# A state-space block with a feed-forward half: which engine makes u, sums over states and multiplies by C

### What is the reference?

```python
Br, Cr = _rope(_rmsnorm(B_raw + B_bias, B_norm_w), ...), _rope(_rmsnorm(C_raw + C_bias, C_norm_w), ...)
dA = exp(A * dt[..., None])
Bx = Br[:, :, None, :] * x_path[..., None]
u = (1 - lam) * dt * dA * Bx_prev + lam * dt * Bx
def step(h, inp):                      # over time
    dA_, u_, C_ = inp
    h = dA_ * h + u_
    return (h, sum(h * C_[:, None, :], axis=-1))
y = (scan(step) + x_path * D) * silu(z)
x = x + layernorm(y @ W_out.T)         # attention half, on layernorm(x)
x = x + layernorm(ffn(layernorm(x)))   # 256 -> 1024 -> 256, gelu, two layer norms
```

### What does the change do?

u of pair 7 alone comes from PE, that of pair 3 from POOL. The totals over the states (of the squares, and of B*C) are two reductions on DVE instead of trees of additions on POOL. -mean*rstd of two layer norms is made by ACT, and the hidden half's mean is squared by ACT straight from PSUM. Ten pairs of h*C in a chunk are on DVE instead of nine. All step tables are new (here the main ones of the pairs; `FILLS`, `ACT_AT` and the others changed in nearly every entry).

```diff
-DVE_PAIRS = ((2,), (1, 5), (3, 4, 6), (1, 3, 6))
+DVE_PAIRS = ((3, 4), (1, 6), (1, 2, 5, 6), (1, 6))
...
-    PE_PAIRS = (NP // 2 - 1, NP - 1)
-    N_PE = len(PE_PAIRS)
+    PE_PAIR = NP - 1
...
 POOL_AT = {
-    "bc": -17, "scale_bc": -12, "angles": -12, "rope": -9,
+    "bc": -16, "scale_bc": -10, "angles": -10, "rope": -9,
 }
...
-                if i + 1 in PE_PAIRS and live(now):
-                    make_u_pe(now, m, i + 1)
+                if i == PE_PAIR - 1 and live(now):
+                    make_u_pe(now, m)
...
# scalar_program, factors()
+                w.wait_ge(s_rstd[of], c + 1)
+                step(e.activation(nmr2[:, 0, :], rstd2[:, :], ACT.Identity, scale=-1.0))
+                after_step()
+                for j in range(NJ):
+                    ins = e.activation(nmr2[:, 1, j:j + 1], mv2[:, j, 0:1], ACT.Identity, scale=nmr2[:, 0, j:j + 1])
+                ins.then_inc(s_nmr[of], 1)
...
# scalar_program, hidden_factors()
-                step(e.activation(nmr2[:, 0, sl], mv2[:, sl, 0], ACT.Square))
+                for j in range(2):
+                    ins = e.activation(nmr2[:, 0, 2 * half + j:2 * half + j + 1],
+                                       psum_f[use[f"dn{half}{'ab'[j]}", c][0]][:, DM:DM + 1], ACT.Square)
+                step(ins)
...
-                for a in range(2 * N_PE):
+                for a in range(2):
                     for c in due(s, ACT_AT[f"diag{a}"]):
                         make_diagonals(c, a)
...
# vector_program
-            def mean_factors(of, c):
...
+            def sum_squares(c):
+
+                w.wait_ge(s_bc_sq, c + 1)
+                w.wait_ge(s_rms, c)
+                e.tensor_reduce(ms[:, :, :], bc_sq[:, :, :, :].rearrange("p j n a -> p j a n"), AX, ALU.add
+                                ).then_inc(s_ms, 1)
+
+            def sum_products(c):
+
+                w.wait_ge(s_rows, c + 1)
+                w.wait_ge(s_static, 1)
+                if c:
+                    wait_full(w, "ncs", c - 1)
+                e.tensor_reduce(ncb[:, 1:NJ + 1], bc_sq[:, :, :, 0], AX, ALU.add, negate=True).then_inc(s_ncb, 1)
...
# gpsimd_program
             def make_u(p):
                 c, m, i = p // STEPS, p // NP % KE, p % NP
-                if i in PE_PAIRS:
+                if i == PE_PAIR:
                     return
...
-                w.wait_ge(s_rms, c)
-                n = NS // 2
-                while n > 1:
-                    step(e.tensor_tensor(bc_sq[:, :, 0:n, :], bc_sq[:, :, 0:n, :], bc_sq[:, :, n:2 * n, :], ALU.add))
-                    after_step()
-                    n //= 2
-                e.tensor_tensor(ms[:, :, :], bc_sq[:, :, 0, :], bc_sq[:, :, 1, :], ALU.add).then_inc(s_ms, 1)
...
-                sum_states(cb[:, :].unsqueeze(2), lambda lo, hi: bc_sq[:, :, lo:hi, 0])
...
-                e.tensor_scalar(ncb[:, 1:NJ + 1], cb[:, :], -1.0, None, ALU.mult).then_inc(s_rows, 1)
+                w.wait_ge(s_ms, c + 1)
+                e.tensor_tensor(bc_sq[:, :, :, 0], made[:, :, :, 0], made[:, :, :, 1], ALU.mult).then_inc(s_rows, 1)
```

More of the change, by code:

```diff
@@ L20 @@
 SCAN_TABLE = "natural_log_exp_and_others"
-DVE_PAIRS = ((2,), (1, 5), (3, 4, 6), (1, 3, 6))
+DVE_PAIRS = ((3, 4), (1, 6), (1, 2, 5, 6), (1, 6))
 FILLS = (
[4 rows of a table removed]
-    ("px3", -19, 3), ("prep_w", -20, 2), ("prep_bias", -11, 3), ("prep_mean", 3, 3), ("r34", -18, 3), ("dtp", -16, 1),
[4 rows of a table removed]
[4 rows of a table added]
+    ("px3", -20, 1), ("prep_w", -20, 2), ("prep_bias", -9, 3), ("prep_mean", 0, 3), ("r34", -17, 0), ("dtp", -16, 0),
[4 rows of a table added]
 )
@@ L43 @@
 PE_AT = {
-    "dn0": (54, 54, 54), "dn1": (63, 63, 65), "sq0": 55, "sq1": 66,
+    "dn0": (54, 54, 54), "dn1": (63, 64, 65), "sq0": 56, "sq1": 65,
 }
 ACT_AT = {
-    "ssm_rows": -18, "fac_x": -24, "fac_bc": -15, "fac_attn": 45, "fac_ffn": 45, "fac_hid0": 57, "fac_hid1": 67,
-    "fac_last0": 58, "fac_last1": 68, "norm_x": -23, "move_x": -22, "silu_x": -19, "lam": -10, "turned": -13,
[4 rows of a table removed]
+    "ssm_rows": -17, "fac_x": -23, "fac_bc": -12, "fac_attn": 42, "fac_ffn": 44, "fac_hid0": 58, "fac_hid1": 67,
+    "fac_last0": 58, "fac_last1": 69, "norm_x": -23, "move_x": -22, "silu_x": -18, "lam": -12, "turned": -13,
[4 rows of a table added]
 }
 DVE_AT = {
-    "nmr_x": -24, "nmr_ffn": 46, "x_stats": -26, "ssm": -16, "sums": -12, "cum": -12, "lambda": -7, "w0": -3,
-    "q0": -3, "w1": 5, "q1": 6, "w2": 6, "q2": 8, "w3": 15, "q3": 16, "blast": 24, "attn_sum": 45, "hid0": 57,
-    "hid_out0": 58, "hid1": 67, "hid_out1": 68, "last_sum0": 60, "last_sum1": 69,
+    "x_stats": -24, "ssm": -15, "squares": -12, "cb": -7, "sums": -11, "cum": -11, "lambda": -7, "w0": -6, "q0": -4,
+    "w1": -1, "q1": -1, "w2": 8, "q2": 8, "w3": 18, "q3": 19, "blast": 24, "attn_sum": 43, "hid0": 58, "hid_out0": 58,
+    "hid1": 67, "hid_out1": 69, "last_sum0": 59, "last_sum1": 70,
 }
 POOL_AT = {
-    "bc": -17, "scale_bc": -12, "angles": -12, "rope": -9,
+    "bc": -16, "scale_bc": -10, "angles": -10, "rope": -9,
 }
@@ L65 @@
 SP_AT = {
-    "x": -26, "rows": -12, "pieces": -12, "blast": 18, "res": 47, "out": 75,
+    "x": -19, "rows": 1, "pieces": 1, "blast": 28, "res": 54, "out": 81,
 }
@@ L173, in block_kernel @@
         bc_sq = sb("bc_sq", [P, NJ, NS, 2])
-        cb = sb("cb", [P, NJ])
         ms = sb("ms", [P, NJ, 2])
@@ L190, in block_kernel @@
         b_last = sb("b_last", [P, NS])
-        b_cols = sb("b_cols", [P, NJ, 2 * N_PE])
+        b_cols = sb("b_cols", [P, NJ, 2])
         rows_sb = sb("rows_sb", [NSSM, TC])
@@ L249, in block_kernel @@
         s_lam, s_ang, s_sin = semaphore("s_lam"), semaphore("s_ang"), semaphore("s_sin")
-        s_bc, s_rows, s_bcols, s_diag = semaphore("s_bc"), semaphore("s_rows"), semaphore("s_bcols"), semaphore("s_diag")
+        s_bc, s_bc_sq, s_ncb = semaphore("s_bc"), semaphore("s_bc_sq"), semaphore("s_ncb")
+        s_rows, s_bcols, s_diag = semaphore("s_rows"), semaphore("s_bcols"), semaphore("s_diag")
         s_blast = semaphore("s_blast")
@@ L347, in block_kernel @@
             state_done.append((s_state, n_state))
[L349 to L355, removed]
         def live(c):
@@ L419, in load_piece @@
                     w.wait_ge(*p_done[k * NP + j])
-                    if j in PE_PAIRS:
-                        w.wait_ge(s_u_pe, u_by_pe(k, j))
-                    else:
-                        w.wait_ge(s_u, u_by_pool(k, j))
-                if j in PE_PAIRS:
+                    if j == PE_PAIR:
+                        w.wait_ge(s_u_pe, k + 1)
+                    else:
+                        w.wait_ge(s_u, (NP - 1) * k + j + 1)
+                if j == PE_PAIR:
                     e.dma_start(bcb[:, n, 1, :], rows_dram[c][2 * n + 1, :].partition_broadcast(P)).then_inc(
@@ L448, in sync_program @@
                     wait_wq(w, KE * (c + 1))
[L449 to L452, removed]
+                    for n in (2 * PE_PAIR, 2 * PE_PAIR + 1):
+                        e.dma_start(b_last[:, n:n + 1], rows_dram[c][2 * n, TC - 1:TC].partition_broadcast(P)
+                                    ).then_inc(s_blast_in, 16)
                 for c in due(s, SP_AT["rows"]):
@@ L550, in shift_ncb @@
             def shift_ncb(c):
-                w.wait_ge(s_rows, c + 1)
+                w.wait_ge(s_ncb, c + 1)
                 w.wait_ge(s_static, 1)
@@ L592, in turn_w, with make_u_pe @@
                 blocks_turned(f"wt{m}", c, lambda j: ws_sb[:, m % 2, j * P:(j + 1) * P])
-            def make_u_pe(c, m, i):
+            def make_u_pe(c, m):
                 after_read(f"wt{m}", c)
-                w.wait_ge(s_diag, 2 * (N_PE * c + PE_PAIRS.index(i) + 1))
-                p = (KE * c + m) * NP + i
+                w.wait_ge(s_diag, 2 * (c + 1))
+                p = (KE * c + m) * NP + PE_PAIR
                 for a in range(2):
@@ L601, in make_u_pe @@
                         ins = e.matmul(da_bank(p, a)[:, j * P:(j + 1) * P], w_turned[m][:, j * P:(j + 1) * P],
-                                       bcb[:, 2 * i + a, 0, j * P:(j + 1) * P], start=True, stop=True)
+                                       bcb[:, 2 * PE_PAIR + a, 0, j * P:(j + 1) * P], start=True, stop=True)
                 ins.then_inc(s_u_pe, 1)
@@ L876, in move_h_half @@
             def move_h_half(half):
-                w.wait_ge(s_u_pe, N_PE * KE * NCH)
+                w.wait_ge(s_u_pe, KE * NCH)
                 wait_full(w, "up13", TAIL - 1)
@@ L925, in make_diagonals @@
             def make_diagonals(c, a):
-                i = PE_PAIRS[a // 2]
                 w.wait_ge(s_bcols, c + 1)
-                if c:
-                    w.wait_ge(s_u_pe, u_by_pe(KE * c - 1, i))
+                w.wait_ge(s_u_pe, KE * c)
                 for j in range(NJ):
-                    ins = e.activation(bcb[:, 2 * i + a % 2, 0, j * P:(j + 1) * P], ident[:, :], ACT.Identity,
```

(68 more changed lines are left out.)

### Where does the old version spend its time?

One profiled execution on the slowest core, in us unless ns is written; L12 is line 12 of the kernel. 1 busy time (PEld: TensorE's weight loads), 2 busy tenths in 40 slices (PEclk: granted clock), 3 DMA queues, 4 the chain that ended last, 5 costly groups with the idle time before them and its releaser, 6 DMA issues.

```text
span 2261.2 us, 35267 instructions
## 1 busy us (share of the span) xinstructions
PE 1999.3 (88%) x12514; PEld 1666.2 (74%) x12514; DVE 1902.4 (84%) x3365; ACT 1705.6 (75%) x3262; POOL 1914.8 (85%) x1332
## 2 busy tenths in 40 slices
PE   4586989999898998989899898989989898998887
PEld 2466687787877778787777878777777777777776
DVE  4778889798988979898897989889898997989871
ACT  4375787878878787886878788687877868788566
POOL 0689899898989989899998989989898998989960
PEclk8798999999999999999999999999999999999999
DMA  2304022040401304040130403013040310404000
GB/s 82 141 1 150 1 79 82 1 160 1 142 19 65 96 1 160 1 139 23 46 115 1 160 1 136 24 45 116 1 151 10 123 38 14 147 1 141 19 1 19
DMA packets 76160, 150.05 MB, mean 66 GB/s; under 512 B 16208, under 2 KB 42320, under 8 KB 75728
## 3 DMA queue, kind: packets, MB, share of 16 engines
q1 hardware_dynamic: 75984, 147.81, 19.7%
HBM read 138.34 MB, written 9.44 MB: 65 GB/s over the span
## 4 chain that ended last, share of the span: by engine, by line
DVE 34%; PE 28%; ACT 27%; issue 6%; POOL 4%; SPq 0%; DMA 0%; DVEq 0%; ACTq 0%; POOLq 0%
DVE ring L1255 18%; DVE psum_da L1255 5%; PE psum_f L498 5%; PE psum_f L632 5%; ACT psum_da L922 4%; PE psum_da L601 4%; PE psum_y L617 3%; PE psum_f L516 2%; ACT wide L1071 2%; PE psum_f L661 2%; ACT dt L1006 2%; DVE ring L1263 2%; POOL ring L1614 2%; ACT bcb L931 2%; ACT L1071 1%
## 5 line engine op out<-in xcount | busy, mean ns | idle before, releaser
L1621 POOL TENSOR_TENSOR ring<-ring,bcb 128x1024 f32<-128x1024 f32 x368 | 868.7, 2366 | 155.9 <-DVE state L1267 155.8
L1614 POOL TENSOR_TENSOR ring<-ws_sb,bcb 128x1024 f32<-128x1024 f32 x384 | 907.1, 2372 | 8.4 <-DMA bcb<-rows 8.4
L922 ACT ACTIVATE psum_da<-dt,a_sb 128x512 f32<-128x512 f32 x768 | 510.3, 686 | 210.1 <-DVE ring L1255 156.7
L1255 DVE TENSOR_TENSOR_SCAN ring<-psum_da,state,ring 128x512 f32<-128x512 f32 x476 | 583.8, 1268 | 58.5 <-ACT psum_da L922 57.5
L617 PE MATMUL psum_y<-ident,ring 128*128 128x128 f32 x4096 | 519.8, 275 | 19.1 <-POOL ring L1621 19.1
L617 PEld LDWEIGHTS psum_y<-ident,ring 128*128 128x128 f32 x4096 | 470.3, 142 | 85.5 <-issue 42.2
L661 PE MATMUL psum_f<-h_t,w_sb 128*128 128x256 f32 x1000 | 239.9, 386 | 31.0 <-ACT yg L960 21.4
L1255 DVE TENSOR_TENSOR_SCAN psum_da<-psum_da,state,ring 128x512 f32<-128x512 f32 x196 | 251.9, 1285 | 9.5 <-ACT psum_da L922 9.0
L1255 DVE TENSOR_TENSOR_SCAN ring<-ring,state,psum_da 128x512 f32<-128x512 f32 x168 | 205.3, 1264 | 62.7 <-ACT ring L922 55.9
L661 PEld LDWEIGHTS psum_f<-h_t,w_sb 128*128 128x128 f32 x1000 | 182.3, 191 | 70.1 <-ACT yg L960 25.0
L671 PE MATMUL psum_f<-w_sb,wide 128*128 128x257 f32 x960 | 219.8, 384 | 1.7 <-ACT wide L1071 1.1
(11 more groups left out here) (234 smaller groups left out, 3175.4 us busy)
## 6 DMA issues: line engine op xcount, KB each, us to landing
bcb<-rows SPq DMA_DIRECT2D x192, 512.0 KB, 5.3
bcb<-rows SPq DMA_DIRECT2D x64, 256.0 KB, 5.7
x_in<-x SPq DMA_DIRECT2D x17, 512.0 KB, 5.4
x<-x SPq DMA_DIRECT2D x15, 512.0 KB, 3.8
out<-x SPq DMA_DIRECT2D x15, 512.0 KB, 2.8
w_sb<-w SPq DMA_DIRECT2D x2, 1024.0 KB, 8.5
w_in_sb<-w_in SPq DMA_DIRECT2D x1, 1024.0 KB, 5.5
rows<-rows_sb SPq DMA_DIRECT2D x16, 64.0 KB, 1.6
```

The costliest lines, as they stand in the source:

```text
L922: e.activation(dst, dt_of(c, m), ACT.Exp, scale=a_sb[:, m, 2 * i + a:2 * i + a + 1]).then_inc(s_da, 1)
L1255: e.tensor_tensor_scan(dst, in0, in1, 0.0 if first(c) else state[:, m, n:n + 1], ALU.mult, ALU.add).then_inc(s_scan, 1)
L1614: e.tensor_tensor(ring[:, p % RING, :, :], wb, bcb[:, 2 * i:2 * i + 2, 0, :], ALU.mult).then_inc(s_u, 1)
L1621: e.tensor_tensor(ring[:, p % RING, :, :], ring[:, p % RING, :, :], bcb[:, 2 * i:2 * i + 2, 1, :], ALU.mult).then_inc(s_p_pool, 1)
```

### How long did it take before?

| | |
|---|---|
| time, median of 3 runs | 2261.69 us (2260.59 to 2261.9) |
| profiled execution, its time | 2263.07 us |
| its span | 2261.2 us, mean granted PE clock 0.969 |
| busy PE / PEld | 1999.3 us (88%) / 1666.2 us (74%) |
| busy DVE / ACT / POOL | 1902.4 (84%) / 1705.6 (75%) / 1914.8 us (85%) |
| chain that ended last, by engine | DVE 34%, PE 28%, ACT 27%, issue 6%, POOL 4% |
| of it, u by PE (PE psum_da L601) | 4% |
| of it, diagonals (ACT bcb L931) | 2% |

### Did it help?

Run time went down by 2.9%.

The changed kernel takes 2196.28 us (median of 3 runs, 2195.17 to 2196.98) against 2261.69 us: ratio 0.9713, 95% interval 0.9694 to 0.9732, so 65 us or 2.9% less. The forecast was 28 us less. All the runs of this document are in the same, fast state of the chip.

What follows compares the result with a forecast made beforehand. No single engine was taken to bound the kernel: PE, POOL, DVE and ACT hold each other up through PSUM banks, a ring and in-order queues. 55 us of gain against 27 us of loss gave 28 us, so 2234 us, range 2188 to 2276.

Steps and rivals of the forecast that it cites:

- PE loses 133 us, POOL gains 79, DVE and ACT come out even: Busy time by engine: PE -133 us from halved u products and diagonals, POOL +79 us, DVE and ACT about unchanged.
- POOL becomes the fullest engine, at 131.5 of 140 us, with room to spare: Middle 140 us stretch: POOL rises from 126.5 to about 131.5 us busy, the fullest engine, with 8.5 us to spare.
- 27 us of POOL's added work are paid: POOL comes onto the path; of its 79 us added, 27 us is lost where it lags behind the scans.
- 55 us come back from the 6% of the chain that u's products and the diagonals held: PE's u products (4%) and ACT's diagonals (2%) in the chain: half is 68 us, 55 us taken as gain.
- The strongest way to the other side: Rival: u only two pairs ahead, POOL's 79 us mostly paid, order hides nothing more; some 2285 us; slower given 0.25.

### Why was the prediction right in its direction and wrong in its size?

**The main cause.** The gain of 65 us is DVE's idle time, which fell by 75 us while its busy time rose by 9. Of the 75 us, 71 lay before its scans: the wait for dA from ACT fell from 146 to 66 us, while the two new claims on the engines, POOL's 78 us of added work and u of one pair fewer from PE, cost DVE only 8 us more of waiting. What set the wait for dA is the order of the steps and not who makes u: it was 61 to 66 us in three kernels with the new step tables (in one of them with one step moved and two added), and 146 to 159 us in four with the old ones. With the division of work equal (pair 3's u, the sums and the same pairs of h*C on the same engines) the kernel took 2234.7 us under the new tables and 2371.3 us under the old ones, so the order is worth 137 us there. But it did not gain by itself in the kernels that were run: with pair 3's u put back on PE under the new tables (its diagonals at steps chosen by hand) DVE waited 171 us for u from PE instead of 9, and the kernel took 2387.1 us. And with only that pair's u moved to POOL under the old tables it took 2316.1 us, 52 us more than before on the same chip. The gain needs both.

**"PE loses 133 us, POOL gains 79, DVE and ACT come out even"**: right. The trace has -133, +78, +9 and -7 us.

**"POOL becomes the fullest engine, at 131.5 of 140 us, with room to spare"**: the first half was right; POOL works 136.0 of 140 us in the same stretch, because the period got shorter. It is probably what sets the period now: the sums over states put back on POOL, 32 us of its busy time, made the kernel 38 us slower, though DVE was 10 us busier there as well. Its 78 us of added work went into its own idle time: before the products h*C it stood idle 156 us before the change and 39 us after.

**"27 us of POOL's added work are paid"**: this term was priced as if the rest of the order stood still, and for that order it was too low. The whole new division of work under the old tables took 2344.4 us, 80 us more than before (with 55 us of waiting at a reduction whose step had to be chosen). In the new order DVE's wait for u from POOL rose by 8 us in all.

**"55 us come back from the 6% of the chain that u's products and the diagonals held"**: this term failed. Its size is near the sum by luck, its reason is wrong. DVE had waited only 9.4 us for u from PE before, and waits 9.3 us after. The prediction added that scans of such a pair also wait longest for what feeds them, and so they did: 65 us of the wait for dA lay before them, one group alone with 55.9 us. But moving pair 3's u to POOL and nothing else left that wait where it was, 65.7 us before pair 7's scans alone and 145.8 us in all. What came back is ACT's dA, and the new order of the steps brought it. The share of a chain was taken for a price; the idle time of the scans by what ended it was the better row.

**The step that failed** is thus that the sum had no term for the new positions; the order comes up only in the rival, as one that "hides nothing more". Under the old order the work that its terms describe made the kernel slower, by 52 us for the pair alone and 80 us for the whole division: the forecast had the right direction for a wrong reason. The missing term measured 137 us, the two sets of tables against each other with the same division of work. One place in the old order could be read from the trace: ACT waited 3.65 us a chunk for DVE's statistics with silu and two table loads behind it, and DVE then 2.98 us for the dA behind those, some 46 us over the kernel.

**How far that place carries the gain** is only in part shown. With the two factors of the norms and the sum between them put at one step again in the changed kernel, and nothing else changed, it took 2255.9 us, 60 us more. But these 60 us are not ACT's wait come back: DVE's wait for dA stayed at 64 us. They are 34 us more of DVE's waiting for the first factors and 27 us more for u from PE, whose projections stood idle 3.67 us a chunk for the sum; after it PE's granted clock was 0.50 and four products took 3.75 us instead of 1.88. In the kernel before, PE hardly waited for that sum (0.2 us in all). The same bunch taken apart in the kernel before, with its work unchanged, removed 89 us of waiting for dA and added 105 us of waiting for u from PE and 98 us of two other waits for PE; it took 2357.1 us. There one piece of PE's work met a bank that was freed a step too late, a collision made by the thirteen numbers of that run, and the in-order queue and the lower clock passed it on.

**The strongest way to the other side** ("POOL's added work is mostly paid, and the new order hides nothing more, some 2285 us") did not happen, but it is what the old order does: 2344.4 us with the whole new division, 2316.1 us with the pair alone.

**What stays open.** The new tables change 96 positions and the PSUM bank of 34 pieces of PE's work. Which of them, beyond those of the norms, carry the rest was not separated, nor what the banks and the positions bring each. Nor was it tried whether tables laid anew for two pairs from PE would do as well; the 2387.1 us are for that division under tables laid for the other.

### What carries over to other kernels?

When four in-order engines are each 75 to 90% busy and hand buffers to one another, read from the trace for every group on the fullest consumer what ended its idle time, and look for the places where two engines cross twice within one step (a factor, a sum, another factor), and for the queue of a third engine that needs the buffer they free. Two numbers that made such a crossing cost 60 us here, with no instruction added. Price a move of work together with the order it will run in: moving one pair cost 52 us in the order laid for the old division and was part of a gain of 65 us in one laid for the new, and the new tables made a kernel with the neighbouring division 5.5% slower than the one before. An idle stretch of PE can cost more than it lasts: twice here the granted clock was at its lower level just behind a wait of over 3 us.

### What did the runs show that was not expected?

A tiny scan on DVE with all its operands in SBUF (`before<-ones,before,dt_sum`, 128x4) is held while POOL works. It has a mean of 0.29 us in the kernel before and 1.91 us in the one with pair 3 alone moved, 1.19 us in the changed kernel with its sums back on POOL. The timeline of the kernel with pair 3 alone moved:

```profile
847.96 4.70 POOL L1600 TENSOR_TENSOR ring<-ws_sb,bcb 128x1024 f32<-128x1024 f32 x2
...
850.58 2.11 DVE L1407 TENSOR_TENSOR_SCAN before<-ones,before,dt_sum 128x4 f32<-128x4 f32 x1
852.59 0.58 POOL L1639 TENSOR_TENSOR bc<-bc,rms 128x64 f32<-128x64 f32 x2
```

and of the kernel before:

```profile
831.61 0.54 POOL L1653 TENSOR_TENSOR bc<-bc,rms 128x64 f32<-128x64 f32 x2
831.72 0.14 DVE L1415 COPY before<-before 128x1 f32<-128x1 f32 x1
831.90 0.28 DVE L1419 TENSOR_TENSOR_SCAN before<-ones,before,dt_sum 128x4 f32<-128x4 f32 x1
```

In the first the scan ends at 852.69 (850.58 + 2.11), as POOL's product ends at 852.66 (847.96 + 4.70); in the second only short instructions of POOL are about. The large scans, which have one operand in PSUM, keep 1.27 us in every kernel. The Trainium skill, "SBUF — State Buffer", section "SBUF: two separate sides", says that a DVE instruction with two SBUF inputs and a GpSimd instruction that reads SBUF exclude each other for the whole of the instruction that was first; the trace agrees. Over 16 chunks this is 26 us of DVE's busy time in the kernel with pair 3 alone moved (30.6 against 4.6 us), 14 us with the sums back on POOL (19.0 us), and 1.2 us in the changed kernel (5.8 us). It is a candidate for a part of the 52 us that moving the pair alone cost, and of the 38 us of the sums; no run takes it apart.
